# Attention by sampling: keys and values prepared two sequences ahead, bias matmuls from bf16 parts, the sum of samples in two halves later in the step

### What does this kernel compute?

```python
# L0 ffn: y = real(ifft(fft(x) @ w)) + bias
# L1 attention by sampling, 16 heads of 8, 5 samples for each query and head
K = k @ Wk.T + bk; V = v @ Wv.T + bv; Qp = q @ Wq.T + bq
off = Qp @ Woff.T + boff
loc_x = mod(ref + off + loc, sign_lens)
ix = ((loc_x / (key_len - 1) * 2 - 1 + 1) * key_len - 1) / 2
x0 = floor(ix); dx = ix - x0; i0 = int(x0); i1 = i0 + 1
sk = 0.5 * ((1 - dx) * gather_pad0(Kh, i0) + dx * gather_pad0(Kh, i1))
sv = 0.5 * ((1 - dx) * gather_pad0(Vh, i0) + dx * gather_pad0(Vh, i1))
attn = softmax(einsum('bhqd,bhqkd->bhqk', Qh / sqrt(HD), sk))
ctx = einsum('bhqk,bhqkd->bhqd', attn, sv)
x = x + ctx @ Wo.T + bo
```

### What does the change do?

- The bias rows are laid out three times, cut on GpSimd in the first attention into three bf16 parts in rows 0 to 2, and added by one bf16 matmul with a matrix whose first three rows are ones (Fourier layer and sampling attention).
- Keys and values are projected, split and shifted two sequences ahead, in four buffers where there were two; the shift has two semaphores.
- The sum over the samples is cut in two halves, after the fourth and the sixth sampling of a step (before: whole, after the second); the output projection moves from after the fourth to after the ninth, ScalarE's copy of the sum behind the third copy of values, and VectorE's update of x to the end of the step.
- One-hots are on VectorE before and after.

```diff
-        with p.Fori(0, G) as g:
+        for b in range(GB):
+            prepare(0, b)
+        own = core.const["part_rows"]
+        nc.gpsimd.tensor_copy(part[0], core.bias_all).then_inc(split, 1)
+        p.wait_ge(split, 1)
+        nc.gpsimd.tensor_tensor(left, core.bias_all, part[0], ALU.subtract).then_inc(split, 1)
+        p.wait_ge(split, 2)
+        nc.gpsimd.tensor_copy(part[1], left).then_inc(split, 1)
+        p.wait_ge(split, 3)
+        nc.gpsimd.tensor_tensor(part[2], left, part[1], ALU.subtract).then_inc(split, 1)
+        p.wait_ge(split, 4)
+        for i in range(3):
+            nc.gpsimd.tensor_tensor(part[i], part[i], own[:, i:i + 1].to_broadcast([P, N]), ALU.mult).then_inc(split, 1)
+        p.wait_ge(split, 7)
+        nc.gpsimd.tensor_tensor(part[0], part[0], part[1], ALU.add).then_inc(split, 1)
+        p.wait_ge(split, 8)
+        nc.gpsimd.tensor_tensor(core.all_parts, part[0], part[2], ALU.add).then_inc(core.parts_set, 1)
+        with p.Fori(1, G) as g:
             for b in range(GB):
...
                     nc.tensor.matmul(out, xT[:, (half * 2 + b) * P:(half * 2 + b + 1) * P], m, start=True, stop=False)
-                    ins = nc.tensor.matmul(out, core.ones_row, core.bias["ffn0"], start=False, stop=True)
+                    ins = nc.tensor.matmul(out, core.three_rows, core.bias_parts["ffn0"], start=False, stop=True)
                 ins.then_inc(yd.sem, 1)
...
     hots = [arena.take(R * P, BF16) for _ in range(2)]
-    kvs = [arena.take(3 * GT, BF16) for _ in range(2)]
+    kvs = [arena.take(3 * GT, BF16) for _ in range(GB)]
     kvr = arena.take(2 * P)
...
-        return kvs[b % 2].rearrange("p (s i n) -> p s i n", s=3, i=2)
+        return kvs[b % GB].rearrange("p (s i n) -> p s i n", s=3, i=2)
...
             p.wait_ge(pwd.sem, pwd.at(g, b + 1))
+            p.wait_ge(vpd.sem, vpd.at(g, b))
             at = b % GB * 2 * R
...
         def step(g, b):
+            if more(g, b + 3):
+                turn_in(g, b + 3)
             if more(g, b + 2):
-                turn_in(g, b + 2)
-            if more(g, b + 1):
-                split_kv(g, b + 1)
+                split_kv(g, b + 2)
             if b and more(g, b - 1):
         turn_in(0, 1)
+        turn_in(0, 2)
         split_kv(0, 0)
+        split_kv(0, 1)
         step(0, 0)
     def sp(s):
-        s.wait_ge(kzero, 2)
+        s.wait_ge(kzero, GB)
             s.wait_ge(kvl.sem, kvl.at(g, 2 * (b + 1)))
-            s.dma_start(parts(b)[0:MOST, :, 1], parts(b)[1:MOST + 1, :, 0]).then_inc(kvx.sem, 16)
-            s.dma_start(parts(b)[MOST:P - 1, :, 1], parts(b)[MOST + 1:P, :, 0]).then_inc(kvx.sem, 16)
+            s.dma_start(parts(b)[0:MOST, :, 1], parts(b)[1:MOST + 1, :, 0]).then_inc(kvx[b % 2].sem, 16)
+            s.dma_start(parts(b)[MOST:P - 1, :, 1], parts(b)[MOST + 1:P, :, 0]).then_inc(kvx[b % 2].sem, 16)
...
         def step(g, b):
-            if more(g, b + 1):
-                shift_kv(g, b + 1)
             if more(g, b + 2):
+                shift_kv(g, b + 2)
                 spread_places(g, b + 2)
         spread_places(0, 0)
+        shift_kv(0, 1)
         spread_places(0, 1)
...
             nc.tensor.matmul(out, cT[:, at:at + P], wkv, start=True, stop=False)
-            nc.tensor.matmul(out, core.ones_row, core.bias["a1_kv"], start=False, stop=True).then_inc(kvp.sem, 1)
+            nc.tensor.matmul(out, core.three_rows, core.bias_parts["a1_kv"], start=False, stop=True).then_inc(kvp.sem, 1)
...
             if m == 0:
-                t.wait_ge(kvx.sem, kvx.at(g, 32 * (b + 1)))
+                t.wait_ge(kvx[b % 2].sem, kvx[b % 2].at(g, 32 * (b // 2 + 1)))
             if m % 2 == 0:
                 t.wait_ge(hot.sem, hot.at(g, c + 1))
-            k5 = kvs[b % 2].rearrange("p (s i k e) -> p s i k e", s=3, i=2, k=2)
+            k5 = kvs[b % GB].rearrange("p (s i k e) -> p s i k e", s=3, i=2, k=2)
             for j in range(8):
...
-        def sum_ctx(g, b):
-            t.wait_ge(vpd.sem, vpd.at(g, b + 1))
-            t.wait_ge(cxc.sem, cxc.at(g, b))
-            t.wait_ge(xd.sem, xd.at(g, b))
-            for r in range(2 * NK):
+        def sum_ctx(g, b, half):
+            if half == 0:
+                t.wait_ge(vpd.sem, vpd.at(g, b + 1))
+                t.wait_ge(cxc.sem, cxc.at(g, b))
+                t.wait_ge(xd.sem, xd.at(g, b))
+            for r in range(half * NK, (half + 1) * NK):
                 ins = nc.tensor.matmul(bank[7][:, 0:P], pv[:, r * P:(r + 1) * P], core.ident,
                                        start=r == 0, stop=r == 2 * NK - 1)
-            ins.then_inc(cxt.sem, 1)
+            if half == 1:
+                ins.then_inc(cxt.sem, 1)
             nc.tensor.matmul(bank[7][:, P:2 * P], cxT, wo, start=True, stop=False)
-            nc.tensor.matmul(bank[7][:, P:2 * P], core.ones_row, core.bias["a1_out"], start=False, stop=True) \
+            nc.tensor.matmul(bank[7][:, P:2 * P], core.three_rows, core.bias_parts["a1_out"], start=False, stop=True) \
                 .then_inc(yd.sem, 1)
             if not more(g, b):
-                sum_ctx(g, b - 2)
+                sum_ctx(g, b - 2, 0)
+                sum_ctx(g, b - 2, 1)
                 project_out(g, b - 2)
                 sample(g, b * OCTS + m)
-                if m == 1 and more(g, b + 1):
-                    project_kv(g, b + 1)
-                if m == 1 and b >= 2:
-                    sum_ctx(g, b - 2)
-                if m == 3 and b >= 2:
+                if m == 1 and more(g, b + 2):
+                    project_kv(g, b + 2)
+                if m in (3, 5) and b >= 2:
+                    sum_ctx(g, b - 2, (m - 3) // 2)
+                if m == 8 and b >= 2:
                     project_out(g, b - 2)
...
-            a.wait_ge(gat.sem, gat.at(g, (b - 1) * OCTS))
+            a.wait_ge(gat.sem, gat.at(g, (b - 3) * OCTS))
             nc.scalar.activation(parts(b)[:, 0, 0], bank[6][:, 0:2 * P], ACT.Copy).then_inc(kvh.sem, 1)
...
                 copy_values(g, b - 1, NK - 1)
-            if b >= 2:
-                copy_ctx(g, b - 2)
-            if b and more(g, b - 1):
                 exps(g, b - 1)
             if not more(g, b):
+                copy_ctx(g, b - 2)
                 return
-            if more(g, b + 1):
-                high_part(g, b + 1)
+            if more(g, b + 2):
+                high_part(g, b + 2)
             copy_values(g, b, 0)
...
             copy_values(g, b, 2)
+            if b >= 2:
+                copy_ctx(g, b - 2)
             if b % GB == 0 and more(g, b + 4):
         high_part(0, 0)
+        high_part(0, 1)
         copy_qn(0, 0)
...
             key_products(g, b, 0)
+            if more(g, b + 2):
+                rest_part(g, b + 2)
             if more(g, b + 1):
-                rest_part(g, b + 1)
                 onehot(g, b + 1, 0)
                 place_rows(g, b + 2)
-            if b >= 2:
-                update(g, b - 2)
             for k in range(1, NK):
...
                     cells(g, b + 3, c)
+            if b >= 2:
+                update(g, b - 2)
             if b % GB == 0:
...
     earlier = (k[:, None] < k[None, :]).astype(np.float32)
+    three = np.zeros((P, P), np.float32)
+    three[0:3] = 1.0
     return f32, bf16_bits(np.concatenate([np.eye(P, dtype=np.float32), sel.reshape(P, H * P), earlier,
-                                          np.ones((P, P), np.float32)], axis=1))
+                                          np.ones((P, P), np.float32), three], axis=1))
```

More of the change, by code:

```diff
@@ L282, in stage_attention0 @@
     aoT = arena.take(P)
+    N = sum(BIAS_ROWS.values())
+    left = arena.take(N)
+    part = [arena.take(N, BF16) for _ in range(3)]
+    split = core.sem("a0_split")
     w_in = core.sem("a0_w_in")
@@ L581, in pe @@
         fns["pe"](t)
+        t.wait_ge(core.parts_set, 1)
         t.wait_ge(w_in, 16)
@@ L695, in stage_attention1 @@
     kvl = core.counter("a1_kvl", 2 * GB)
-    kvx = core.counter("a1_kvx", 32 * GB)
+    kvx = [core.counter(f"a1_kvx{i}", 16 * GB) for i in range(2)]
     kzero = core.sem("a1_kzero")
@@ L825, in offsets @@
                 nc.tensor.matmul(out, qpT[:, i * P:(i + 1) * P], woff, start=True, stop=False)
-                ins = nc.tensor.matmul(out, core.ones_row, core.bias["a1_off"], start=False, stop=True)
+                ins = nc.tensor.matmul(out, core.three_rows, core.bias_parts["a1_off"], start=False, stop=True)
             ins.then_inc(off.sem, 1)
@@ L907, in pe @@
         project_kv(0, 0)
+        project_kv(0, 1)
         turn_q(0, 0)
@@ L917, in act @@
         a.wait_ge(w_in, 48)
-        a.wait_ge(kzero, 2)
+        a.wait_ge(kzero, GB)
         def copy_q(g, b):
@@ L1129, in dve @@
         rest_part(0, 0)
+        rest_part(0, 1)
         wrap_rest(0, 0, c)
@@ L2491 @@
 BIAS_ROWS = {"a0_v": P, "a0_out": P, "ffn0": P, "a1_kv": 2 * P, "a1_off": 80, "a1_out": P, "router2": 8}
-CONSTS = {"ident": P, "ones_row": P, "ones_row_cut": P, "head_mask": H, "neg_half": B,
```

(14 more changed lines are left out.)

### What did one profiled run look like?

The page is one execution under the profiler, slowest core; times in us unless marked ns, Lnnn a source line. Parts: engine busy times, 40 slices in busy tenths (PEclk is TensorE's granted clock), DMA queues, the critical chain, the costliest instruction groups (busy, mean ns, idle before and its releaser), DMA issues.

```text
span 2909.7 us, 67644 instructions
## 1 busy us (share of the span) xinstructions
PE 1996.3 (69%) x21992; PEld 1611.6 (55%) x21993; DVE 1587.1 (55%) x4478; ACT 926.5 (32%) x2717; POOL 1172.3 (40%) x1231
## 2 busy tenths in 40 slices
PE   3999857887882795599999964955333275877760
PEld 2666647787772464377777753643222144766650
DVE  3666569999975334655555554445565651222225
ACT  2333212221222242356666621312222113444430
POOL 1000123333335444222222223221677763777771
PEclk9999868888885898599999975985555578898985
DMA  2000035665543122000000031112111333333326
GB/s 84 1 0 1 6 124 194 199 210 194 190 158 127 48 72 85 16 1 0 0 0 0 0 134 49 34 43 83 44 49 49 89 95 87 104 96 97 98 54 260
DMA packets 149020, 231.02 MB, mean 79 GB/s; under 512 B 32815, under 2 KB 109163, under 8 KB 147243
## 3 DMA queue, kind: packets, MB, share of 16 engines
q1 hardware_dynamic: 123747, 181.87, 19.8%
q0 software_dynamic: 25088, 46.59, 4.8%
HBM read 172.82 MB, written 60.02 MB: 80 GB/s over the span
## 4 chain that ended last, share of the span: by engine, by line
PE 39%; issue 19%; DVE 14%; POOL 14%; ACT 6%; DMA 4%; SPq 2%; DVEq 1%; POOLq 0%; ACTq 0%
POOL m_sorted_x L1985 8%; POOL m_y L2008 4%; ACT scratch L1435 3%; PE psum L2138 3%; PE psum L1324 2%; PE psum L2132 2%; PE psum L432 2%; PE psum L2158 2%; PE psum L1333 2%; PE psum L1349 2%; PE psum L453 2%; PE psum L1377 2%; PE psum L863 2%; DVE scratch L2477 2%; DVE scratch L1055 1%
## 5 line engine op out<-in xcount | busy, mean ns | idle before, releaser
L1985 POOL DMA_INDIRECT m_sorted_x<-scratch x352 | 342.7, 973 | 128.5 <-issue 103.7
L2454 DVE COPY scratch<-psum 88x512 f32<-88x512 f32 (+2 forms) x156 | 107.3, 688 | 419.6 <-PE psum L2145 414.1
L2008 POOL DMA_INDIRECT m_y<-xnT,scratch x224 | 220.2, 983 | 220.2 <-ACT xnT L2250 142.7
L863 PE MATMUL psum<-scratch 128*128 128x32 bf16 x7680 | 218.6, 179 | 69.7 <-issue 34.2
L1220 POOL TENSOR_TENSOR scratch<-scratch 128x1024 f32<-128x1024 f32 x64 | 121.4, 1897 | 351.9 <-DVE scratch L1268 351.9
L863 PEld LDWEIGHTS psum<-scratch 128*128 128x128 bf16 x7680 | 214.1, 97 | 79.9 <-issue 70.0
L2138 PE MATMUL psum<-scratch,xnT 128*128 x784 | 187.6, 384 | 89.1 <-issue 60.9
L2008 POOL DMA_INDIRECT m_y<-scratch x200 | 196.6, 983 | 95.8 <-issue 47.9
L1435 ACT ACTIVATE scratch<-psum,scratch 128x128 f32<-128x128 f32 x512 | 179.7, 376 | 136.1 <-DVE scratch L1261 136.1
L2138 PEld LDWEIGHTS psum<-scratch,xnT 128*128 128x128 f32 x784 | 134.8, 209 | 116.6 <-issue 106.6
L2158 PE MATMUL psum<-scratch 88*128 (+2 forms) x1248 | 174.2, 284 | 26.7 <-DVE scratch L2454 9.3
(11 more groups left out here) (334 smaller groups left out, 4901.3 us busy)
## 6 DMA issues: line engine op xcount, KB each, us to landing
scratch<-a_places SPq DMA_DIRECT2D x160, 512.0 KB, 6.4
scratch<-m_sorted_x SPq DMA_DIRECT2D x432, 65.0 KB, 1.8
scratch<-m_y SPq DMA_DIRECT2D x16, 1024.0 KB, 5.6
scratch<-in_m_up SPq DMA_DIRECT2D x1, 5808.0 KB
m_sorted_x<-scratch POOLq DMA_INDIRECT x352
m_sorted_x<-in_m_pad SPq DMA_DIRECT2D x83, 65.0 KB, 2.5
scratch<-scratch SPq DMA_DIRECT2D x32, 168.0 KB, 2.6
scratch<-in_ctx SPq DMA_DIRECT2D x2, 2048.0 KB, 12.0
```

The lines of the kernel that those rows point to most:

```text
L863: ins = nc.tensor.matmul(sampled[c % 4][:, h * 4 * DH:(h + 1) * 4 * DH], hots[b % 2][:, at:at + P], k5[:, s, :, :, h * DH:(h + 1) * DH], s ...
L1985: nc.gpsimd.indirect_dma_start(out=sorted_x, out_offset=bass.IndirectOffsetOnAxis(ap=index[i][:, n:n + 1], axis=0), in_=staged[i][:, n * R ...
L2008: nc.gpsimd.indirect_dma_start(out=y_rows, out_offset=bass.IndirectOffsetOnAxis(ap=y_index[q][:, i:i + 1], axis=0), in_=ys[q % RING][:, i ...
L2454: nc.vector.tensor_copy(hTs[u % 2][0:rows], bank[6 + u % 2][0:rows, :]).then_inc(hc.sem, 1)
```

### What were the times without the change?

| what | value |
|---|---|
| median of three runs | 2917.91 us (2914.91 to 2920.0) |
| the profiled execution, its own time | 2911.52 us |
| its span in the trace | 2909.7 us |
| granted TensorE clock, mean | 0.814 |
| first to last sampling matmul (L863) | 405.3 to 862.1 us |
| window 500 to 600 us: TensorE, VectorE, GpSimd busy | 84.52, 91.45, 38.63 us |
| window 600 to 700 us: TensorE, VectorE, GpSimd busy | 79.74, 92.72, 38.44 us |

### What did the forecast say?

VectorE was taken to bound the sampling attention and TensorE the Fourier layer. The terms 14 + 7 - 3 = 18 us off 2917.9 gave 2900 us, range 2878 to 2922 us.

### Did it help?

The kernel now needs 0.76% more time.

The changed kernel takes 2939.87 us, median of four runs (2935.14 to 2941.77), beside 2917.11 us for the kernel before (four runs). The ratio is 1.0076 with a 95% interval of 1.0063 to 1.0089: slower by 22.8 us, where 18 us faster was forecast.

The account below looks back on a forecast made before the run.

Parts of the forecast that it names:

- ScalarE no longer stands behind the sum: Sampling attention: ScalarE's copy of the high part is freed from the sum of samples; within the 14 us counted.
- VectorE is the limit, and its wait for the high part loses 14 of 18.7 us: Sampling attention: only VectorE's waits and slowed instructions can give time; its wait for keys' and values' high part gives 14 us.
- The Fourier layer gives 7 us, TensorE is the limit there: Fourier layer: biases of L598 take 14.0 us; VectorE's own work soon sets the pace, so 7 us are counted.
- Two more zeroed buffers cost 3 us: Ahead of the layer norm's rstd: two more buffers zeroed on GpSimd, 1392 ns each, add 3 us.
- Making the bias parts hides under the first attention: First attention: GpSimd's making of the bias parts is hidden there; no cost in the sum.
- I count nothing for the weighing of the values; at worst it falls on the one-hots: Sampling attention: GpSimd's weighing, 2609 ns, starts later, off L1019 but onto other one-hots; counted as nothing.
- The strongest way to the other side: Sampling attention: weighing falls wholly on one-hots, about 1 us more in each of 32 batches; kernel ends at 2932 us.

### Why was the prediction wrong?

**The main cause, for which the prediction had no term.** It took VectorE for the limit of the sampling attention and added up only what the change takes from VectorE's waits. For the sum of samples moved later in the step it named two effects, that ScalarE no longer stands behind the sum and that GpSimd's weighing falls elsewhere, and put no price on what the new place makes TensorE wait for. This is the step that failed: it did not ask what lets TensorE run ahead of VectorE. The change puts ScalarE's copy of the summed samples behind its third copy of values, which waits for VectorE's third key product, and the output projection on TensorE, in order with the sampling, waits for that copy. Once in each group of four sequences VectorE does a part of the group's cell arithmetic ahead of that product, and TensorE stood 7.38 us in front of the projection; all its waits for that copy are 51.0 us, where they were 5.2. TensorE then came to the turn of its loop without a lead, stood there again (6.47 and 1.97 us), and VectorE waited 32.7 us for samples where it had waited 2.4.

With nothing but that one copy on ScalarE moved ahead of the third copy of values, the changed kernel took 2910.34 us, ratio 0.9970 (0.9956 to 0.9984) to the kernel before, where the changed kernel had 1.0076 (1.0063 to 1.0089); the sampling fell from 469.6 to 448.1 us and VectorE's wait for samples to 9.4. With the late sum alone, the late copy included, added to the kernel before, that kernel took 2933.8 us, ratio 1.0053 (1.0036 to 1.0070), and the sampling 472.3 us against 456.8. So the place of the copy is shown to be the main cause, from both sides. What the moved copy gave beyond the 21.5 us of the sampling, some 8 us in later layers, no run explains. Even with it moved, the kernel is only 0.3% faster than the one before, about 7 of the 18 us that were forecast; the other terms, below, were too large as well.

What stops TensorE at the turn of the loop is "issue" in the trace, time without a wait that the profile shows. It comes in two pieces. Over the five turns the first was 5.78 to 6.47 us in the changed kernel and 5.50 to 6.36 us with the late sum alone, but 3.40 to 3.88 us with the copy moved and 3.75 to 4.09 us with the sum put back; in the kernel before it was 3.36 to 3.84 us, put down to a DMA. So it is longer in the two kernels with the late copy. The second was 1.80 to 2.77 us in all five. Its cause was not tested. The Trainium skill, in "Runtime: NRT & Kernel Launch", section "Instruction fetch mechanics", says that a taken branch to a target outside the window in the engine's memory forces a fetch before work can go on; by that rule each turn of the loop would cost TensorE a stop, and the place of these stops, once in four sequences, agrees.

**"VectorE is the limit, and its wait for the high part loses 14 of 18.7 us."** The first half was right for the kernel before and stopped being so by the change. The 14 us were mis-sized: 16.5 us of the wait stayed, a gain of 2.2. Seven of the 30 waits before were long ones of 1.09 to 1.91 us, 10.4 us together, in which ScalarE stood behind the sum of samples; these went, as the prediction says. But one of 2.00 us came at the start of the stage and five of 1.33 us at the turns of TensorE's loop, where ScalarE waits for the projection's bias matmul, and 24 waits of 0.27 to 0.35 us stayed. In those ScalarE does not wait for the projection: its copy of the high part stands directly behind its exponentials (L982), which wait for VectorE:

```profile
558.01 0.27 ACT L982 ACTIVATE scratch<-scratch 128x80 f32<-128x80 f32 x1 [2.38 <-DVE scratch L1107]
558.18 0.37 ACT L970 ACTIVATE scratch<-psum 128x256 bf16<-128x256 f32 x1
```

```profile
558.67 0.42 DVE L1081 TENSOR_TENSOR scratch<-psum,scratch 128x256 f32<-128x256 f32 x1 [0.35 <-ACT scratch L970]
```

Neither a shorter bias nor preparing for a later sequence touches that order on ScalarE. With the bias parts alone the wait was 20.2 us, with two sequences ahead and bias parts but the old order of the sum 13.9, and with the one copy moved 11.5.

**"The Fourier layer gives 7 us, TensorE is the limit there."** Its additions to x ran from 344.7 to 364.4 us before and from 350.8 to 369.8 after: 19.7 and 19.0 us, a gain of 0.7. The other kernels repeat it: 19.0 or 18.9 us in the four with bias parts, 19.7 us with the late sum alone. The bias matmuls did become cheaper (14.0 us before; after, the first of these lines, 340 to 375 us):

```profile
L621 PE MATMUL psum<-bias_parts,consts_bf 128*128 128x128 bf16 x32 | 7.8, 243 | 0.0
...
L752 POOL MEMSET scratch<- 128x1536 bf16 x4 | 5.4, 1392 | 0.0
```

But from 350 to 362 us the chain of waits of the kernel before has only VectorE's addition (35.9%), its statistics (14.4%), its sequencer's part and issue. Two additions in turn, 1.12 and 1.40 us apart, were the pace already, and TensorE at 9.07 of 10 us busy (350 to 360) was only close behind. The busy share named the wrong engine; the chain names the right one.

**"Two more zeroed buffers cost 3 us."** Right in kind and near in size: from the Fourier layer's last addition to the first projection of queries it is 18.4 us before (364.4 to 382.8) and 20.7 after (369.8 to 390.5), 2.3 us more. It is 18.4 us in the two other kernels with two buffers, and 20.6 or 20.7 in the three others with four. In the chain after, the zeroing (L752) has 2.67 us directly behind the last addition.

**"Making the bias parts hides under the first attention."** It did not. GpSimd's splitting takes 35.8 to 50.0 us, and VectorE's normalising, 34 to 52 us, is held up, before and after:

```profile
L217 DVE TENSOR_SCALAR ln_xn<-x,ln_moments,ln_rstd 128x128 f32 x20 | 5.9, 346 | 7.1 <-PE psum L242 5.7 <-POOL ln_rstd L230 1.4
```

```profile
L217 DVE TENSOR_SCALAR ln_xn<-x,ln_moments,ln_rstd 128x128 f32 x17 | 15.6, 980 | 2.9 <-PE psum L242 1.5 <-POOL ln_rstd L230 1.4
```

The same instruction takes 980 ns in the mean instead of 346, and the first mask of queries starts at 59.1 instead of 53.1 us. It starts at 59.1 us with the bias parts alone as well, and at 52.8 with the splitting held back until the norm is done. The whole kernel with the bias parts alone is even with the one before (ratio 1.0002, 0.9989 to 1.0014), so what the shorter matmuls give back and what the splitting takes seem to be of one size. What the 6.0 us cost at the end of the kernel is not settled: with the splitting held back the first attention ended no earlier in the trace. The Trainium skill, "SBUF — State Buffer", section "SBUF: two separate sides", describes an exclusive lock on a port pair that GpSimd and VectorE share, among others for VectorE instructions with two inputs in SBUF, with the loser blocked for the other's whole instruction. The trace with the splitting held back agrees: VectorE's subtraction of two such inputs, 0.22 us alone, took 1.87 us beside a GpSimd instruction of 1.80 us.

**"I count nothing for the weighing of the values; at worst it falls on the one-hots."** The one-hots went the other way, from 1078 to 923 ns in the mean. The slowed cell instruction did not go: 2.62 us were spent in L1019 before, and after the change the next instruction of the same arithmetic (L1051) takes 2.52 us, ahead of the third key product. The strongest way to the other side that the prediction named ended at 2932 us, near the measured 2940, but for a reason that did not happen: that nearness is luck.

**What preparing two sequences ahead is worth.** With the sum put back, two sequences ahead and bias parts together shorten the sampling from 456.8 to 448.5 us; the bias parts alone give 3.0 of that. In those executions the sampling starts at 418.0 and 412.3 us, against 405.3 before, and the totals are even (0.9994 and 1.0002, both with 1 in the interval). Starts of the sampling differ by some us even where nothing ahead of it was changed: it is 411.2 us with the late sum alone, 5.9 later than before, and there the granted clock from 315 to 325 us is 0.50, where it was 0.77 and 0.84. So of the 8.8 us by which the changed kernel starts its sampling later, a part may be such a difference, and the price of the change ahead of the sampling is not settled.

### What carries over to other kernels?

When an engine is at 92% busy because another one runs ahead of it, the lead of that other one is a resource: look for each wait in the leader's order that ends only by work of the follower, and count how many pieces of lead it leaves. A small copy on a third engine passes such a wait on when it stands behind a copy that follows the slow engine; move it ahead of that one. In a loop of short instructions, take the pace from the chain of waits and not from the busy share of an engine.

### What was unexpected of the hardware?

- The first piece of the stop at the turn of TensorE's loop was 3.36 to 3.84 us in the kernel before, 5.78 to 6.47 us in the changed kernel, and 3.40 to 3.88 us with ScalarE's copy of the sum moved forward. Why it is longer where TensorE comes from the wait for the late copy is open.
- VectorE's 128x128 float32 normalising rose from 346 to 980 ns in the mean beside GpSimd's 128x856 instructions of 0.9 to 1.8 us; ten of the normalising instructions in a row took 12.91 us.
- A float32 bias matmul of 256 columns came as two entries of 513 ns in the mean, the bf16 one as a single entry of 310 ns.
